# Moving the small softmax steps of the router, and the reciprocals of the attention normalisers, from VectorE to ScalarE and GpSimd

## The chip, the cores and the metric

The kernel runs on one core of one Trainium2 chip. The metric is the device time of one execution in microseconds, as the median of three runs. All data are float32 apart from a few constant and scratch tiles in bfloat16. Engine names as the profile writes them: PE is TensorE, PEld its weight loads, DVE is VectorE, ACT is ScalarE, POOL is GpSimd, SP is SyncE, which issues the DMAs.

## The reference

One block of a vision transformer over 64 images, 198 tokens each (196 patches, a token and a class token), width 128:

```python
h = tokens(x) @ W + b + pos                      # 14x14 patches, 198 rows per image
h = h + attention(layernorm(h))                  # 8 heads of 16
h = h + ffn(layernorm(h))                        # 16 experts

# attention: the 26 largest scores of each row only
attn = einsum('bhle,bhse->bhls', Q, K) / scale
topv, top_idx = top_k(attn, 26)
attn_w = zeros_like(attn).at[..., top_idx].set(softmax(topv))
out = einsum('bhls,bhse->bhle', attn_w, V)

# ffn: each expert takes the 24 tokens of an image with the largest affinity
affinity = softmax(x @ gate_weight, axis=-1)     # over the 16 experts
gating, index = top_k(affinity.T, 24)
x_e = gelu(x[index] @ w1 + b1) @ w2 + b2
out[index] += gating * x_e
```

Two softmaxes matter here. The one over the 26 kept scores needs 1 / (sum of 26 exponentials) for every row of every head. The one over the 16 logits of the router is computed for each token.

## The kernel before

Two images form a group, and there are 32 groups. A group's attention scores, 8 heads x 198 rows x 2 images, are laid out as 25 tiles of 128 rows x 198 columns. The program is a software pipeline written out by hand: `all_steps` runs 36 steps on each engine, and in step k each engine works on stages of several groups at once. `s.runs(lag)` and `s.group(lag)` name the group that is `lag` steps behind: lag 0 embeds and projects, lag 1 scores the 25 tiles and finds their top values, lag 2 finishes the attention, lag 3 routes tokens to experts, lag 4 runs the experts and writes out. A step has 25 slots t, one for each tile. Every engine executes its list in the order in which the code writes it, and semaphores join the engines; nothing reorders at run time.

On VectorE a step is made of units, a first one of three tiles and eleven of two (`UNITS`). In each unit, four rounds r find eight maxima of each tile (`found`, MAX8, line 730) and knock them out (`take`, a MATCH_VALUE_LOAD and a MATCH_REPLACE8, line 741). The small work of other lags stands in two hooks: `between` after the MAX8s of a round, `after` behind its replacements. The lines that the change touches there:

- `lmax` (line 777, slot 1, lag 3): maximum of the 16 logits, read from PSUM `pO`, of 4 x 99 tokens
- `lsh` (line 753, slot 2): logits less maximum; ScalarE then makes `lex` (line 1006) of it by one Exp
- `lsum` (line 781, slot 3): sum of `lex`; `linv` (line 760, slot 4): its reciprocal. GpSimd then multiplies them into `aff` (line 572), TensorE transposes `aff` into the free rows of score tile 8 (line 1104), where VectorE's MAX8 of tile 8 finds the top tokens on the way
- `rinv` (line 770, slot 4, lag 2): reciprocal of the 25 columns of sums in `topex`. GpSimd spreads it in slot 7 to `rtail` (line 559) and `rwide` (line 562), and TensorE broadcasts these in slot 10

ScalarE makes in each unit `nmax`, the negated maxima (line 1022), and `ex`, the exponentials of the scores (line 1030); in slot 2 also the exponential of `topex` (line 1001) and `lex`. GpSimd multiplies `ex` by the mask `left` into `prob` (line 630) two slots behind. `left`, `ex` and `prob` have 5 buffers, so VectorE's first replacement of tile n waits for the `prob` of tile n - 5. TensorE scores the tiles in pairs into two PSUM banks, `pS`, and may score a pair when the exponentials of the pair two before are made.

Of the kernel before, what the change touches and what calls it, by code (L numbers as in the profile page):

```python
# [15 lines left out]
def vit_block(nc, x, cls_tok, tok_W, tok_b, tok_token, tok_pos, Wq, bq, Wk, bk, Wv, bv, Wo, bo,  # L16
# [4 lines left out]
    ALU = mybir.AluOpType  # L21
# [56 lines left out]
    with ExitStack() as ctx:  # L78
# [53 lines left out]
        topex = sb("topex", [128, T, 32])  # L132
        rinv = sb("rinv", [128, T])
        rtail = sb("rtail", [128, G, L - 192])
        rwide = sb("rwide", [128, T, E])
# [24 lines left out]
        rstd2 = sb("rstd2", [LC, 5, R])  # L160
        lmax = sb("lmax", [LC, R])
        lsh = sb("lsh", [LC, R, NX])
        lex = sb("lex", [LC, R, NX])
# [73 lines left out]
        topex_made = sem("topex_made")  # L237
        sum_step = sem("sum_step")
        inv_made = sem("inv_made")
        tail_inv_made = sem("tail_inv_made")  # L240
        rwide_made = sem("rwide_made")
# [21 lines left out]
        logit_done = sem("logit_done")  # L263
        lmax_made = sem("lmax_made")
        lsh_made = sem("lsh_made")
        lex_made = sem("lex_made")
        lsum_made = sem("lsum_made")
        linv_made = sem("linv_made")
# [163 lines left out]
        def _(pool):  # L432
# [80 lines left out]
            def gather(g, lo, hi, part):  # L513

                pool.wait_ge(top_found[3], g * T + hi)
                pool.wait_ge(nmax_made, g * T + hi)
                pool.wait_ge(sum_step, 5 * g)
                pool.tensor_tensor(topex[:, lo:hi, :], top[:, lo:hi, 0:32],
                                   nmax[:, lo:hi].rearrange("p (t a) -> p t a", a=1).broadcast_to([128, hi - lo, 32]),
                                   ALU.add).then_inc(gathered, 1)  # L520
# [10 lines left out]
            def body(s):  # L531
                for t in range(T):
# [19 lines left out]
                    if t == 7 and s.runs(2):  # L552

                        g = s.group(2)
                        if s.known() and g == 0:
                            pool.wait_ge(sel_made, 3)
                        pool.wait_ge(inv_made, g + 1)
                        pool.wait_ge(ri_done, past(g))
                        pool.tensor_tensor(rtail[:, :, :], tail_sel[:, :, :],
                                           rinv[:, TAIL:TAIL + 1].rearrange("p (a b) -> p a b", b=1)  # L560
                                           .broadcast_to([128, G, L - 192]), ALU.mult).then_inc(tail_inv_made, 1)
                        pool.tensor_scalar(rwide[:, :, :],
                                           rinv[:, :].rearrange("p (n a) -> p n a", a=1).broadcast_to([128, T, E]),
                                           1.0, None, ALU.mult).then_inc(rwide_made, 1)
# [72 lines left out]
        def _(dve):  # L637
# [105 lines left out]
            def between(s, t):  # L743
# [3 lines left out]
                if t == 20 and s.k == 0:  # L747
                    mask_first_queries()
                if t == 2 and s.runs(3):
                    g = s.group(3)  # L750
                    dve.wait_ge(lmax_made, g + 1)
                    dve.wait_ge(lex_made, past(g))
                    dve.tensor_tensor(lsh[:, :, :], pO[0:LC, 0:R * NX].rearrange("p (r e) -> p r e", r=R),
                                      lmax[:, :].rearrange("p (r a) -> p r a", a=1).broadcast_to([LC, R, NX]),
                                      ALU.subtract).then_inc(lsh_made, 1)
                if t == 4 and s.runs(3):
                    g = s.group(3)
                    dve.wait_ge(lsum_made, g + 1)
                    dve.wait_ge(aff_made, past(g))
                    dve.reciprocal(linv[:, :], lsum[:, :]).then_inc(linv_made, 1)  # L760

            def after(s, t):

                if t == 4 and s.runs(2):

                    g = s.group(2)
                    dve.wait_ge(sum_step, 5 * g + 5)
                    dve.wait_ge(tail_inv_made, g)
                    dve.wait_ge(rwide_made, g)
                    dve.reciprocal(rinv[:, :], topex[:, :, 0]).then_inc(inv_made, 1)  # L770

                if t == 1 and s.runs(3):
# [3 lines left out]
                    dve.wait_ge(logit_done, g + 1)  # L776
                    dve.tensor_reduce(lmax[:, :], lg, axis=AX.X, op=ALU.max).then_inc(lmax_made, 1)
                if t == 3 and s.runs(3):
                    g = s.group(3)
                    dve.wait_ge(lex_made, g + 1)  # L780
                    dve.tensor_reduce(lsum[:, :], lex[:, :, :], axis=AX.X, op=ALU.add).then_inc(lsum_made, 1)

# [30 lines left out]
        def _(act):  # L813
# [36 lines left out]
            def others(s, t):  # L850
# [151 lines left out]
                if t == 2 and s.runs(3):  # L1002
                    g = s.group(3)
                    act.wait_ge(lsh_made, g + 1)
                    act.wait_ge(aff_made, past(g))
                    act.activation(lex[:, :, :], lsh[:, :, :], ACT.Exp).then_inc(lex_made, 1)
                if t == 13 and s.runs(4):
# [31 lines left out]
        def _(pe):  # L1039
# [84 lines left out]
            def body(s):  # L1124
                for t in range(T):
# [83 lines left out]
                    if 8 <= t < 12 and s.runs(2):  # L1209

                        p, g = s.parity(2), s.group(2)
                        if t == 8:
                            pe.wait_ge(lsh_made, past(g))
                            pe.wait_ge(pt_copied, (g + 1) * PAIRS)
# [161 lines left out]
```

## Time and profile before

| | before |
|---|---|
| median of 3 runs | 2153.58 us (2151.69 to 2154.45) |
| the profiled execution | 2154.44 us, of which the span is 2152.7 us |
| DVE busy | 2001.5 us (93%) |
| PE busy | 1903.5 us (88%) |
| POOL busy | 1361.3 us (63%) |
| ACT busy | 1162.8 us (54%) |

Times inside the trace count from the start of the span. Busy time of an engine is the time in which at least one of its instructions is under way. VectorE's instructions overlap: each has a duration from its own start to its own end, and the next can start before that end. What one of them costs in an engine that never rests is therefore read from the distance of starts, and not from the duration. In a timeline a row that ends in x2 or x3 is a run of that many equal instructions, with the time from the start of the first to the end of the last.

### The profile page before, as it was taken

The numbers are of one execution on the slowest core, as the hardware profiler recorded it, in microseconds if no ns is written. First come the engines' busy times: TensorE is split into PE (matmuls) and PEld (weight loads), VectorE is DVE, ScalarE is ACT, GpSimd is POOL, SyncE is SP. The second block draws the span as 40 slices with busy tenths as digits, with TensorE's granted clock in tenths as the row PEclk, the third lists the DMA queues.
The fourth block names the chain that finished last, engine by engine and source line by source line (L and its number), as shares of the span: only waits on it lengthen the run. The fifth ranks groups of instructions, "written<-read, shape, count | busy, mean of one in ns | idle before, by whom it ended". The sixth has DMA issues, their size and how long they took to land.

```text
span 2152.7 us, 51649 instructions
## 1 busy us (share of the span) xinstructions
PE 1903.5 (88%) x13675; PEld 1588.6 (74%) x13675; DVE 2001.5 (93%) x10019; ACT 1162.8 (54%) x4044; POOL 1361.3 (63%) x2148
## 2 busy tenths in 40 slices
PE   3677888998988989999998999999999999999898
PEld 3456777777877777787777777877777787777777
DVE  1899999999999999999999999999999999999910
ACT  1344556565565555555556555555656556555432
POOL 3244676766666667667676766667676666666652
PEclk8678999999999899998999999998999899998765
DMA  9643234434323445443344444323444433340000
GB/s 138 78 57 48 38 48 64 64 64 53 56 45 46 59 64 64 56 58 42 48 54 64 64 62 55 51 43 47 64 64 64 54 53 46 48 57 13 5 5 8
DMA packets 152685, 113.60 MB, mean 53 GB/s; under 512 B 13562, under 2 KB 148072, under 8 KB 152392
## 3 DMA queue, kind: packets, MB, share of 16 engines
q1 hardware_dynamic: 152392, 110.30, 38.0%
q8 instruction: 110, 1.80, 0.4%
q14 instruction: 183, 1.50, 0.3%
HBM read 90.98 MB, written 6.49 MB: 45 GB/s over the span
## 4 chain that ended last, share of the span: by engine, by line
DVE 83%; issue 8%; PE 4%; POOL 1%; SPq 1%; DMA 1%; DVEq 1%; ACT 0%; POOLq 0%
DVE left L741 45%; DVE top L730 35%; DVE idxu L688 2%; PE pD L1119 1%; SPq L375 1%; DMA X<-in_x_dram 1%; POOL prob L630 1%; PE pD L1334 1%; DVE rinv L770 0%; PE pA L1049 0%; POOL hotG L605 0%; DVEq L722 0%; PE pO L1220 0%; PE pD L1321 0%; DVEq L738 0%
## 5 line engine op out<-in xcount | busy, mean ns | idle before, releaser
L630 POOL TENSOR_TENSOR prob<-left,ex 128x198 f32<-128x198 f32 x800 | 475.8, 606 | 542.5 <-DVE left L741 396.4
L741 DVE MATCH_REPLACE8 left<-top,left 128x198 f32<-128x198 f32 x2400 | 805.1, 337 | 0.2 <-issue 0.2
L730 DVE MAX8 top<-left 128x8 f32<-128x198 f32 x2400 | 729.8, 341 | 0.0
L1030 ACT ACTIVATE ex<-pS,nmax 128x198 f32<-128x198 f32 x800 | 296.0, 423 | 197.4 <-DVE left L741 193.6
L1346 PE MATMUL pT<-ident,prob 128*99 128x128 f32 x1600 | 356.8, 310 | 33.3 <-POOL prob L630 33.0
L1022 ACT ACTIVATE nmax<-top 128x2 f32<-128x2 f32 (+1 forms) x384 | 79.1, 206 | 561.5 <-issue 483.7
L1346 PEld LDWEIGHTS pT<-ident,prob 128*99 128x99 f32 x1600 | 243.7, 183 | 134.0 <-issue 65.6
L1087 PE MATMUL pS<-KT,QM 128*128 128x198 f32 x1024 | 267.9, 387 | 68.4 <-ACT ex L1030 67.6
L1049 PE MATMUL pA<-tokWT,X 126*99 126x128 f32 (+1 forms) x1280 | 282.2, 366 | 27.5 <-DMA X<-in_x_dram 27.5
L1049 PEld LDWEIGHTS pA<-tokWT,X 126*99 126x99 f32 (+1 forms) x1280 | 266.9, 283 | 29.4 <-DMA X<-in_x_dram 15.2
L741 DVE MATCH_REPLACE8 left<-top,pS 128x198 f32<-128x198 f32 x800 | 272.1, 342 | 0.0
L621 POOL TENSOR_SCALAR hotS<-tok_iota,slotv 96x198 f32<-96x198 f32 x256 | 264.9, 1036 | 0.0
L1087 PEld LDWEIGHTS pS<-KT,QM 128*128 128x128 f32 x1024 | 192.9, 221 | 81.1 <-ACT ex L1030 79.9
L730 DVE MAX8 top<-pS 128x8 f32<-128x198 f32 x800 | 245.6, 344 | 6.7 <-PE pS L1087 6.6
L1299 PE MATMUL pD<-hotG,xn 99*128 99x384 f32 x256 | 142.2, 648 | 77.1 <-POOL hotG L605 77.0
L605 POOL TENSOR_SCALAR hotG<-idxb,row_tok 99x384 f32<-99x384 f32 x128 | 157.8, 1242 | 81.0 <-ACT idxb L957 77.6
L864 ACT ACTIVATE PT<-pT 99x256 f32<-99x256 f32 (+1 forms) x576 | 177.3, 368 | 29.9 <-PE pT L1346 28.7
L741 DVE MATCH_VALUE_LOAD left<-top,left 128x8 f32 x2400 | 157.5, 66 | 0.1
L1299 PEld LDWEIGHTS pD<-hotG,xn 99*128 99x128 f32 x256 | 54.4, 242 | 126.7 <-POOL hotG L605 110.4
L1119 PEld LDWEIGHTS pD<-XG,w1s 128*128 128x128 f32 x1024 | 144.3, 213 | 2.2 <-issue 0.2
L1119 PE MATMUL pD<-XG,w1s 128*128 128x48 f32 x1024 | 145.7, 290 | 0.0
L1119 PEld LDWEIGHTS pD<-HID,w2s 128*128 128x128 f32 x1024 | 141.6, 209 | 0.9
(179 smaller groups left out, 3273.5 us busy)
## 6 DMA issues: line engine op xcount, KB each, us to landing
X<-in_x_dram SPq DMA_DIRECT2D x192, 150.1 KB
X<-in_x_dram SPq DMA_DIRECT2D x192, 149.3 KB
X<-in_x_dram SPq DMA_DIRECT2D x192, 148.5 KB
HR<-Hs SPq DMA_DIRECT2D x32, 198.0 KB
out_dram<-Y SPq DMA_DIRECT2D x32, 198.0 KB
QM<-QT SPq DMA_DIRECT2D x248, 24.8 KB, 1.9
PT<-in_L_tok_W_dram SPq DMA_DIRECT2D x1, 294.0 KB, 3.0
PT<-in_L_ffn_b_dram SPq DMA_DIRECT2D x6, 8.0 KB
```

The source lines that it names most:

```text
L605: pool.tensor_scalar(hotG[:, 2 * i + c, :], idxb[:, :], row_tok[:, c:c + 1], None, ALU.is_equal).then_inc(hotG_made, 1)
L621: pool.tensor_scalar(hotS[:, i, c, :], tok_iota[:, :], slotv[:, 0, i, c:c + 1], slotv[:, 1, i, c:c + 1], ALU.is_equal, ALU.mult).then_inc( ...
L630: pool.tensor_tensor(prob[:, q.buf, :], left[:, q.buf, :], ex[:, q.buf, :], ALU.mult) \
L730: dve.max(top[:, q.t, at:at + 8], src).then_inc(top_found[r], 1)
L741: dve.match_replace(left[:, q.buf, :], what, src, TAKEN).then_inc(taken[r], 1)
L864: ins = act.activation(dst[:, m.img, c, first:last + 1, 0:128], src[:, sides, c, :], ACT.Relu, scale=1.0 / TAKEN)
L1030: act.activation(ex[:, q.buf, :], pS[q.bank][:, q.cols], ACT.Exp, bias=nmax[:, q.t:q.t + 1]) \
L1049: ins = pe.matmul(dst, src, tokWT[0:kp, part, :], start=part == 0, stop=False)
L1087: pe.matmul(dst[:, 0:L], qm[:, q.img, q.head, 0:128], k[:, q.img, :], start=True, stop=True) \
L1119: ins = pe.matmul(pD[a][:, G * CAP * n:G * CAP * (n + 1)], w[:, e, :], rhs, start=False, stop=n == NX // 2 - 1)
L1299: ins = pe.matmul(pD[i][:, 0:SLOTS], xn2[s.parity(3)][:, 2 * i + c, :], hotG[:, 2 * i + c, :], start=c == 0, stop=c == 1)
L1346: ins = pe.transpose(pT[m.bank][0:LC, at:at + 128], prob[:, m.buf, LC * c:LC * c + LC], ident[:, :])
```

## The change

The router's softmax: VectorE now writes the negated maximum (`nlmax`), and ScalarE makes the exponentials straight from PSUM, one call for each of the 4 chunks of 16 logits, with `nlmax` as the bias and the sum as the accumulated output. `lsh` and `lsum` on VectorE are gone; `linv` stays. The attention normalisers: the `rinv` reciprocal on VectorE is gone. ScalarE makes exp(-ln(sum)) in slot 5, and GpSimd makes one Newton step of it in slot 7, three small instructions ahead of `rtail`.

```diff
@@ gpsimd @@
                 pool.wait_ge(sum_step, 5 * g)
+                pool.wait_ge(inv_step, 3 * g)
                 pool.tensor_tensor(topex[:, lo:hi, :], top[:, lo:hi, 0:32],
...
                         pool.wait_ge(inv_made, g + 1)
                         pool.wait_ge(ri_done, past(g))
+                        pool.tensor_tensor(rfix[:, :], rinv[:, :], topex[:, :, 0], ALU.mult).then_inc(inv_step, 1)
+                        pool.wait_ge(inv_step, 3 * g + 1)
+                        pool.tensor_scalar(rfix[:, :], rfix[:, :], -1.0, 2.0, ALU.mult, ALU.add).then_inc(inv_step, 1)
+                        pool.wait_ge(inv_step, 3 * g + 2)
+                        pool.tensor_tensor(rinv[:, :], rinv[:, :], rfix[:, :], ALU.mult).then_inc(inv_step, 1)
+                        pool.wait_ge(inv_step, 3 * g + 3)
                         pool.tensor_tensor(rtail[:, :, :], tail_sel[:, :, :],
@@ vector @@
-                if t == 2 and s.runs(3):
-                    g = s.group(3)
-                    dve.wait_ge(lmax_made, g + 1)
-                    dve.wait_ge(lex_made, past(g))
-                    dve.tensor_tensor(lsh[:, :, :], pO[0:LC, 0:R * NX].rearrange("p (r e) -> p r e", r=R),
-                                      lmax[:, :].rearrange("p (r a) -> p r a", a=1).broadcast_to([LC, R, NX]),
-                                      ALU.subtract).then_inc(lsh_made, 1)
                 if t == 4 and s.runs(3):
                     g = s.group(3)
-                    dve.wait_ge(lsum_made, g + 1)
+                    dve.wait_ge(lex_made, g + 1)
                     dve.wait_ge(aff_made, past(g))
                     dve.reciprocal(linv[:, :], lsum[:, :]).then_inc(linv_made, 1)
...
-                if t == 4 and s.runs(2):
-
-                    g = s.group(2)
-                    dve.wait_ge(sum_step, 5 * g + 5)
-                    dve.wait_ge(tail_inv_made, g)
-                    dve.wait_ge(rwide_made, g)
-                    dve.reciprocal(rinv[:, :], topex[:, :, 0]).then_inc(inv_made, 1)
...
                     dve.wait_ge(logit_done, g + 1)
-                    dve.tensor_reduce(lmax[:, :], lg, axis=AX.X, op=ALU.max).then_inc(lmax_made, 1)
-                if t == 3 and s.runs(3):
-                    g = s.group(3)
-                    dve.wait_ge(lex_made, g + 1)
-                    dve.tensor_reduce(lsum[:, :], lex[:, :, :], axis=AX.X, op=ALU.add).then_inc(lsum_made, 1)
+                    dve.wait_ge(lex_made, past(g))
+                    dve.tensor_reduce(nlmax[:, :], lg, axis=AX.X, op=ALU.max, negate=True).then_inc(nlmax_made, 1)
@@ scalar @@
-                    act.wait_ge(lsh_made, g + 1)
+                    act.wait_ge(nlmax_made, g + 1)
                     act.wait_ge(aff_made, past(g))
-                    act.activation(lex[:, :, :], lsh[:, :, :], ACT.Exp).then_inc(lex_made, 1)
+                    for r in range(R):
+                        ins = act.activation(lex[:, r, :], pO[0:LC, r * NX:r * NX + NX], ACT.Exp,
+                                             bias=nlmax[:, r:r + 1], accum_out=lsum[:, r:r + 1])
+                    ins.then_inc(lex_made, 1)
+                if t == 5 and s.runs(2):
+                    g = s.group(2)
+                    act.wait_ge(sum_step, 5 * g + 5)
+                    act.wait_ge(tail_inv_made, g)
+                    act.wait_ge(rwide_made, g)
+                    act.activation(rlog[:, :], topex[:, :, 0], ACT.Ln).then_inc(log_made, 1)
+                    act.wait_ge(log_made, g + 1)
+                    act.activation(rinv[:, :], rlog[:, :], ACT.Exp, scale=-1.0).then_inc(inv_made, 1)
@@ tensor @@
                         if t == 8:
-                            pe.wait_ge(lsh_made, past(g))
+                            pe.wait_ge(lex_made, past(g))
```

How the lists of instructions move. VectorE in slots 0 to 5 of one step, before (MAX and MATCH_REPLACE are the rounds of the tiles; a number such as x3 counts equal rows):

```order
L777 TENSOR_REDUCE lmax<-pO 99x4
L730 MAX top<-left 128x8 x3
L753 TENSOR_TENSOR lsh<-pO,lmax 99x64
L741 MATCH_REPLACE left<-top,left 128x198 x3
...
L781 TENSOR_REDUCE lsum<-lex 99x4
L730 MAX top<-left 128x8 x2
L760 RECIPROCAL linv<-lsum 99x4
L741 MATCH_REPLACE left<-top,left 128x198 x2
L730 MAX top<-left 128x8 x2
L741 MATCH_REPLACE left<-top,left 128x198 x2
L770 RECIPROCAL rinv<-topex 128x25
L730 MAX top<-pS 128x8 x2
```

The same stretch of VectorE's list in the changed kernel:

```order
L771 TENSOR_REDUCE nlmax<-pO 99x4
L738 MAX top<-left 128x8 x3
L749 MATCH_REPLACE left<-top,left 128x198 x3
...
L738 MAX top<-left 128x8 x2
L761 RECIPROCAL linv<-lsum 99x4
L749 MATCH_REPLACE left<-top,left 128x198 x2
L738 MAX top<-left 128x8 x2
L749 MATCH_REPLACE left<-top,left 128x198 x2
L738 MAX top<-pS 128x8 x2
```

Three instructions have left the list, and the rounds of the tiles stand as they stood. ScalarE from slot 2 to slot 6, before:

```order
L1001 ACTIVATE topex<-topex 128x800
L1006 ACTIVATE lex<-lsh 99x64
L1022 ACTIVATE nmax<-top 128x2
L1030 ACTIVATE ex<-pS,nmax 128x198 x2
L868 ACTIVATE PT<-pT 99x2x2x64 x2
L864 ACTIVATE PT<-pT 99x128 x2
L1022 ACTIVATE nmax<-top 128x2
L1030 ACTIVATE ex<-pS,nmax 128x198 x2
L982 ACTIVATE XG<-pD 128x8x2x24
L864 ACTIVATE PT<-pT 99x2x128 x2
```

And in the changed kernel:

```order
L992 ACTIVATE topex<-topex 128x800
L998 ACTIVATE lex,lsum<-pO,nlmax 99x16 x4
L1024 ACTIVATE nmax<-top 128x2
L1032 ACTIVATE ex<-pS,nmax 128x198 x2
L859 ACTIVATE PT<-pT 99x2x2x64 x2
L855 ACTIVATE PT<-pT 99x128 x2
L1024 ACTIVATE nmax<-top 128x2
L1032 ACTIVATE ex<-pS,nmax 128x198 x2
L973 ACTIVATE XG<-pD 128x8x2x24
L1006 ACTIVATE rlog<-topex 128x25
L1008 ACTIVATE rinv<-rlog 128x25
L855 ACTIVATE PT<-pT 99x2x128 x2
```

The one `lex` has become four, ahead of `nmax` and `ex` of tiles 3 and 4, and `rlog` and `rinv` stand behind `XG`. No table load of ScalarE is added or moved: both lists hold 65.

## Rows read from the trace of the kernel before

**Rows 1.** The page: busy time, and the chain that ended last.

```profile
PE 1903.5 (88%) x13675; PEld 1588.6 (74%) x13675; DVE 2001.5 (93%) x10019; ACT 1162.8 (54%) x4044; POOL 1361.3 (63%) x2148
...
DVE 83%; issue 8%; PE 4%; POOL 1%; SPq 1%; DMA 1%; DVEq 1%; ACT 0%; POOLq 0%
```

**Rows 2.** Busy time by stretch: from, to, length; then us (count) by engine, PE clock.

```profile
184.00:2047.00 1863.00, 1701.85 (x12642) 1424.42 (x12641) 1859.61 (x9334) 1070.72 (x3742) 1253.00 (x1964) 0.92 0.39 52
```

**Rows 3.** Groups by line, VectorE: count, busy us, mean ns, idle before.

```profile
L770 DVE RECIPROCAL rinv<-topex 128x25 f32<-128x25 f32 x32 | 9.4, 294 | 2.4 <-POOL topex L528 2.4
...
L781 DVE TENSOR_REDUCE lsum<-lex 99x4 f32<-99x64 f32 x32 | 6.4, 199 | 7.4 <-ACT lex L1006 7.4
L753 DVE TENSOR_TENSOR lsh<-pO,lmax 99x64 f32<-99x64 f32 x32 | 6.3, 196 | 0.1
```

**Rows 4.** Timeline of VectorE, slots 1 to 5 of one step: start, length, what.

```profile
1117.11 0.88 DVE L730 MAX8 top<-left 128x8 f32<-128x198 f32 x3
1117.92 0.19 DVE L753 TENSOR_TENSOR lsh<-pO,lmax 99x64 f32<-99x64 f32 x1
1118.04 0.07 DVE L741 MATCH_VALUE_LOAD left<-top,left 128x8 f32 x1
...
1123.26 0.20 DVE L781 TENSOR_REDUCE lsum<-lex 99x4 f32<-99x64 f32 x1
1123.38 0.61 DVE L730 MAX8 top<-left 128x8 f32<-128x198 f32 x2
1123.92 0.15 DVE L760 RECIPROCAL linv<-lsum 99x4 f32<-99x4 f32 x1
...
1125.84 0.29 DVE L770 RECIPROCAL rinv<-topex 128x25 f32<-128x25 f32 x1
1126.07 0.56 DVE L730 MAX8 top<-pS 128x8 f32<-128x198 f32 x2
1126.55 0.06 DVE L741 MATCH_VALUE_LOAD left<-top,pS 128x8 f32 x1
```

**Rows 5.** Waits: who waited for whom, total us, times, longest.

```profile
DVE lmax L777 <- PE pO L1257: 31.4, 1, 31.4
...
DVE top L730 <- PE pS L1087: 6.6, 3, 5.6
```

**Rows 6.** Timeline of ScalarE in the same step, slots 2 to 5.

```profile
1121.20 0.26 ACT L1006 ACTIVATE lex<-lsh 99x64 f32<-99x64 f32 x1
1121.54 0.21 ACT L1022 ACTIVATE nmax<-top 128x2 f32<-128x2 f32 x1
1122.21 0.74 ACT L1030 ACTIVATE ex<-pS,nmax 128x198 f32<-128x198 f32 x2 [0.46 <-DVE left L741]
...
1128.01 0.49 ACT L982 ACTIVATE XG<-pD 128x384 f32<-128x384 f32 x1
```

**Rows 7.** Timeline of ScalarE near the end: accumulating calls; Ln and Exp.

```profile
2074.04 0.28 ACT L963 ACTIVATE H<-pO 99x128 f32<-99x128 f32 x1
...
2074.29 0.29 ACT L963 ACTIVATE H<-pO 99x128 f32<-99x128 f32 x1
...
2082.26 0.30 ACT L846 ACTIVATE rstd<-rstd,eps_col 99x4 f32<-99x4 f32 x1
2082.59 0.20 ACT L848 ACTIVATE rstd<-rstd 99x4 f32<-99x4 f32 x1
```

**Rows 8.** Timeline of GpSimd: small chained steps near the end.

```profile
2083.17 0.20 POOL L503 TENSOR_SCALAR rstd<-rstd 99x4 f32<-99x4 f32 x1
2083.45 0.20 POOL L505 TENSOR_TENSOR rstd<-rstd 99x4 f32<-99x4 f32 x1
```

**Rows 9.** Timeline of GpSimd in the step of rows 4, slot 7.

```profile
1129.81 0.20 POOL L559 TENSOR_TENSOR rtail<-tail_sel,rinv 128x12 f32<-128x12 f32 x1
```

**Rows 10.** Timeline of TensorE and VectorE, slot 7 of an earlier step.

```profile
1067.69 0.33 PE L1104 MATMUL pS<-ident,aff 99*32 99x99 f32 x2
...
1068.35 0.62 DVE L730 MAX8 top<-pS 128x8 f32<-128x198 f32 x2
```

More of the change, by code:

```diff
@@ L133, in vit_block @@
         rinv = sb("rinv", [128, T])
+        rlog = sb("rlog", [128, T])
+        rfix = sb("rfix", [128, T])
         rtail = sb("rtail", [128, G, L - 192])
@@ L160, in vit_block @@
         rstd2 = sb("rstd2", [LC, 5, R])
-        lmax = sb("lmax", [LC, R])
-        lsh = sb("lsh", [LC, R, NX])
+        nlmax = sb("nlmax", [LC, R])
         lex = sb("lex", [LC, R, NX])
@@ L238, in vit_block @@
         sum_step = sem("sum_step")
+        log_made = sem("log_made")
         inv_made = sem("inv_made")
+        inv_step = sem("inv_step")
         tail_inv_made = sem("tail_inv_made")
@@ L263, in vit_block @@
         logit_done = sem("logit_done")
-        lmax_made = sem("lmax_made")
-        lsh_made = sem("lsh_made")
+        nlmax_made = sem("nlmax_made")
         lex_made = sem("lex_made")
-        lsum_made = sem("lsum_made")
         linv_made = sem("linv_made")
```

## The prediction

> **What bounds the kernel now.** I read the page first: VectorE is busy for 2001.5 of 2152.7 us, and 83% of the chain that ended last is VectorE's [rows 1]. A mean over the span does not say that VectorE is the limit everywhere, so the second view is busy time by stretch. From 184 to 2047 us VectorE works 1859.61 of 1863.00 us, 99.8%; TensorE 91%, GpSimd 67%, ScalarE 57% [rows 2]. That stretch holds 30 steps, so a step lasts 62.1 us and a tile, of 25, takes 2.5 us. The third view is the list of waits: VectorE waits 31.4 us for the logits, but once, and 6.6 us for scores, in three pieces [rows 5]. A wait that occurs once belongs to filling or emptying the pipeline, not to the steps. So in the 30 steps nothing but VectorE's own list of instructions sets the pace, and a change is worth what it does to that list, as long as the other engines stay ahead. Behind 2047 us the tiles are over and TensorE leads.
>
> **What goes from VectorE, and what it is worth.** Three instructions of a step go: `lsh`, `lsum` and `rinv`. Their durations are 196, 199 and 294 ns [rows 3], but VectorE overlaps its instructions, so the durations are not the price. I read distances of starts [rows 4].
> - `lsh`: from its start, 1117.92, to the next load, 1118.04, is 0.12 us. Without it the load would start at 1117.92.
> - `lsum`: 1123.26 to 1123.38, 0.12 us.
> - `rinv`: 1125.84 to 1126.07 is 0.23 us. But the two MAX8 behind it then need 0.48 us to the next load (1126.07 to 1126.55), where two MAX8 behind `lsum` need 0.54 us (1123.38 to 1123.92). So 0.06 us of it comes back, and 0.17 is its price.
>
> Together 0.41 us for a step. Of the 32 calls of each, the last ones fall behind the tiles, where VectorE idles: `lsh` and `lsum` count 30 times, `rinv` 31 times. 30 x 0.24 + 31 x 0.17 = 7.2 + 5.3 = 12.5 us. The bounds of this term are nothing, if VectorE comes to wait for as much, and 22.1 us, the sum of the three durations in rows 3.
>
> The Trainium skill has a rule that would make it the upper one. "VectorE: DVE Perf Modes", section "The DRAIN you can't avoid", says that after a VectorE instruction the next one does not start until the pipe is empty; it adds that an instruction that is not held starts earlier. By the first half the whole durations would be saved; by rows 4, where MAX8 of 0.88 us for three leave 0.81 us to the next start, the second half applies.
>
> **What stays on VectorE.** `nlmax` takes the place of `lmax`, the same reduction with its sign turned. The trace has no such one; the nearest row is the reduction `lsum`, and I take no difference. At worst the sign costs as much as another small instruction, 0.12 x 30 = 3.7 us; at best a reduction is as cheap as now. It now also waits for the `lex` of the group before, which is a step old. `linv` stays and waits for `lex` instead of `lsum`.
>
> **What ScalarE gets, slot 2.** One `lex` with 0.34 us to the next start (1121.20 to 1121.54) [rows 6] becomes four calls with bias and accumulated sum. The nearest row is the accumulating copy out of PSUM of 128 columns: its calls start 0.25 us apart (2074.04, 2074.29) [rows 7]. I take 1.0 us for four; the lower bound is the 0.34 us of now, the upper one four durations of 0.28 us each with as much again for reading the sum, 2.2 us. The Trainium skill ("ScalarE: Activation LUTs", section "What ACT_TABLE_LOAD costs") gives about 280 ns for a short call with a pointer bias and an overlap of 93 ns between neighbours. By it four calls would be an estimated 0.9 us, and the sum the same.
>
> Who waits for this? First `linv`, in VectorE's own order: all tile work stands behind it. The sums are there at 1121.20 + 1.0 + 0.25 = 1122.45. VectorE arrives at 1123.92 less the 0.24 us saved ahead of it, 1123.68. So 1.2 us are left, and at the upper bound of 2.2 us VectorE just meets it, 1123.65. Second, `nmax` and `ex` of tiles 3 and 4 stand behind the four calls: `nmax` moves from 1121.54 to 1122.2, and `ex`, which until now waited for VectorE until 1122.21 [rows 6], to about 1122.6, 0.4 us later. GpSimd needs them in slot 5, two slots of about 1.6 us ahead of slot 7, which it enters at 1129.81 [rows 9], so near 1126.6. That covers it.
>
> **What ScalarE gets, slot 5.** Ln and Exp of 25 columns stand behind `XG`, which ends at 1128.50 [rows 6]. The nearest pair is Ln 0.30 us with Exp starting 0.33 us behind it, 0.20 us long [rows 7]: `rinv` is ready at 1129.03. Before, it was ready at 1126.13 [rows 4]. GpSimd asks for it at 1129.81 [rows 9], so it still does not wait, with 0.8 us left. `ex` of the next unit comes 2 us later. No table load is added, both functions already run one behind the other.
>
> **What GpSimd gets, slot 7.** Three small dependent instructions. Such ones start 0.28 us apart [rows 8], 0.85 us in all, between 0.6 (three durations of 0.20) and 1.2 us. `rtail` moves to 1130.7 and `rwide` and the `prob` of tile 5 move as far. The `prob` of tile 5 is wanted by VectorE for tile 10, five tiles of 2.5 us behind the start of tile 5 at 1126.07, near 1138.5; with 1.2 us for the spread and 0.6 for itself it ends near 1132.6. TensorE wants `rwide` in slot 10. Both are covered, and GpSimd, at 67%, makes the 0.85 us good in the same step.
>
> **What is late next.** TensorE sets off in a step behind the exponentials of the first unit, ahead of all that is removed, so VectorE gains 0.41 us on it by slot 7. There VectorE needs the transposed affinities. The narrowest of 30 places has them at 1067.69 + 0.33 = 1068.02, and VectorE starts tile 7 at 1068.35 [rows 10]: 0.33 us. Two more groups have the like, the rest 0.5 to 1.7 us. In three groups VectorE then waits 0.1 to 0.15 us: 0.4 us in all, which I take off. Emptying the pipeline costs no more or less, since TensorE leads there and the four calls of `lex` end before GpSimd is free to use them. The sum is 12.5 - 0.4 = 12.1 us.
>
> **The time.** The profiled execution took 2154.44 us, 0.9 us above the median of the three runs. 2154.44 - 12.1 = 2142.3, and against the median 2153.58 - 12.1 = 2141.5. I forecast 2141.5 us.
>
> **Rivals.**
> - Whole durations are saved. For it: each instruction that goes also frees its own tail. Against it: the distances in rows 4. It gives 2153.6 - 22.1 = 2131.5 us. Chance 0.06.
> - TensorE takes part of it back. Its start in slot 3 does not move, `ex` of tiles 3 and 4 is 0.4 us later, and VectorE's lead of 0.41 us meets the affinities at tile 7 in more groups than three. For it: TensorE is at 91% [rows 2] and 0.33 us is a narrow place [rows 10]. Against it: it waited long enough in 27 groups. If half of the groups lost 0.3 us, that is 4.5 us back: 2146 us. Chance 0.11.
> - Slower: VectorE waits at `linv` for ScalarE. If the four calls start 0.75 us apart instead of 0.25, the sums are there at 1121.20 + 3.0 + 0.25 = 1124.45, and VectorE, with all tile work behind it, waits 0.77 us in each step. Net of the 0.41 us it loses 0.36 us x 30 = 11 us: 2165 us. It starts to cost at 0.56 us a call and to make the kernel slower at 0.66 us. Against it: rows 7, 0.25 us for a wider call of the same kind. Chance 0.04.
> - That the change does not do what it says: the lists show all three instructions gone and no table load new, so I give it nothing of its own.
>
> **Chances and range.** The forecast itself has 0.79, with 2139 to 2144 as its own range. What a measurement of this kernel can tell from no change is 0.2%, 4.3 us, so faster means under 2149.3. The forecast, the first rival and most of the second lie there: 0.92 faster. Between 2149.3 and 2157.9, where the sign of `nlmax` and losses at TensorE would have to add up, 0.05. Slower 0.03. The range for 8 in 10 is 2138.5 to 2146.5: it reaches to the second rival above and takes in one more microsecond of noise than the three runs show below.
>
> **What would show it.** In the changed kernel VectorE should be busy to over 99.5% between the first and the last steps, a step should be 0.41 us shorter, and VectorE's list of waits should show no wait at `linv` in the steps. The four calls of `lex` should start 0.25 us apart; `rinv` should be made near its slot 5 and GpSimd should not wait for it. TensorE's row for affinities should be a releaser of tile 7 in a few groups, with 0.1 us each. If VectorE's share falls in the steps, its waits name the step that was wrong. If it stays full and the step is over 0.6 us shorter, durations were the price; if under 0.3 us, then what is left behind got longer.

## The result, and the profile after

The changed kernel takes 2143.68 us (median of 5 runs, 2141.94 to 2144.54), the kernel before 2153.58 us (5 runs, 2151.69 to 2156.25). The ratio is 0.9951, with a 95% interval from 0.9941 to 0.9962: 9.9 us less, where 12.1 were forecast. In microseconds the interval is 8.2 to 12.7 less, so the 2.2 us that are missing are not clear of the noise. The time lies inside the range, and the main mechanism is there, but in the profiled execution one term of the sum, what TensorE takes back, is far larger than forecast.

| | before | after |
|---|---|---|
| median | 2153.58 us | 2143.68 us |
| span of the profiled execution | 2152.7 us | 2142.0 us |
| DVE busy | 2001.5 us | 1988.0 us |
| ACT busy | 1162.8 us | 1203.4 us |
| POOL busy | 1361.3 us | 1383.6 us |

The page of the changed kernel, with the two lines that answer to [rows 1]:

```profile
PE 1903.8 (89%) x13675; PEld 1596.2 (75%) x13675; DVE 1988.0 (93%) x9923; ACT 1203.4 (56%) x4332; POOL 1383.6 (65%) x2244
...
DVE 73%; PE 8%; issue 8%; POOL 2%; DVEq 1%; ACT 0%; POOLq 0%
```

VectorE has lost 96 instructions and 13.5 us of busy time. Its share of the chain that ended last has fallen from 83% to 73%, and TensorE's has doubled from 4% to 8%. A chain that passes over to another engine in the middle of the span is a hint that the first engine waited there. It is no more than a hint: a version shown further below, in which VectorE has no such wait, has 77% and 5%. The stretch of the steps, as in [rows 2]:

```profile
184.00:2036.00 1852.00, 1703.69 (x12628) 1433.57 (x12627) 1844.95 (x9231) 1105.78 (x4001) 1273.21 (x2054) 0.92 0.39 53
```

VectorE now stands still for 7.0 us of it, and before for 3.4. The waits of VectorE in the changed kernel, beside [rows 5]; the columns are total us, times, longest:

```profile
DVE nlmax L771 <- PE pO L1259: 32.3, 1, 32.3
...
DVE linv L761 <- ACT lex L998: 9.1, 2, 4.6
...
DVE top L738 <- PE pS L1106: 2.3, 4, 1.0
DVE top L738 <- PE pS L1093: 1.2, 1, 1.2
```

The last two lines are new. They are the part of the gain that is given back. L1106 is the transposed affinities in tile 8's free rows, waited for at tile 7 in four steps. L1093 is a score of a half tile, waited for once in the last step that has tiles. The wait at `linv` is of the two steps behind the tiles, where VectorE has nothing else to do.

What went right can be seen in VectorE's timeline, in a step without such a wait:

```profile
1359.60 0.88 DVE L738 MAX8 top<-left 128x8 f32<-128x198 f32 x3
1360.41 0.06 DVE L749 MATCH_VALUE_LOAD left<-top,left 128x8 f32 x1
...
1366.16 0.15 DVE L761 RECIPROCAL linv<-lsum 99x4 f32<-99x4 f32 x1
...
1427.99 0.15 DVE L761 RECIPROCAL linv<-lsum 99x4 f32<-99x4 f32 x1
```

Between the three MAX8 and the load there is no `lsh` any more: the load starts 0.81 us behind them, where in [rows 4] `lsh` started and the load came 0.12 later. From one `linv` to the next is the length of a step, 61.83 us. The same two rows of the kernel before:

```profile
1373.14 0.15 DVE L760 RECIPROCAL linv<-lsum 99x4 f32<-99x4 f32 x1
...
1435.40 0.15 DVE L760 RECIPROCAL linv<-lsum 99x4 f32<-99x4 f32 x1
```

62.26 us, so a step without waits is 0.43 us shorter (0.42 by the 61.84 us of most steps); 0.41 were forecast.

Now a step in which VectorE waits. Its timeline, from its first MAX8 to that of tile 7:

```profile
1231.08 0.89 DVE L738 MAX8 top<-pS 128x8 f32<-128x198 f32 x3
...
1247.86 0.34 DVE L749 MATCH_REPLACE8 left<-top,left 128x198 f32<-128x198 f32 x1
1249.18 0.64 DVE L738 MAX8 top<-pS 128x8 f32<-128x198 f32 x2 [0.98 <-PE pS L1106]
```

TensorE in the same step, the scores of slot 3 and the affinities of slot 7:

```profile
1234.61 1.53 PE L1089 MATMUL pS<-KT,QM 128*128 128x198 f32 x4
...
1248.29 0.33 PE L1106 MATMUL pS<-ident,aff 99*32 99x99 f32 x2
```

And the stretch ahead (from, to, length; busy us of PE, PEld, DVE, ACT and POOL; clock, DMA share, GB/s):

```profile
1225.50:1239.00 13.50, 13.50 (x61) 13.17 (x61) 13.50 (x69) 7.98 (x18) 7.00 (x10) 0.51 0.01 3
```

The step after it, TensorE and then VectorE:

```profile
1296.46 0.94 PE L1089 MATMUL pS<-KT,QM 128*128 128x198 f32 x4 [1.47 <-ACT ex L1032]
...
1309.56 0.33 PE L1106 MATMUL pS<-ident,aff 99*32 99x99 f32 x2
```

```profile
1293.99 0.89 DVE L738 MAX8 top<-pS 128x8 f32<-128x198 f32 x3
...
1311.04 0.62 DVE L738 MAX8 top<-pS 128x8 f32<-128x198 f32 x2
```

In the second step TensorE waits for the first exponentials and starts the scores of slot 3 at 2.47 us behind VectorE's first MAX8; VectorE reaches tile 7 at 1311.04, 1.15 us behind the end of the affinities. In the first the clock is at 0.51, the 1.2 GHz level, from 1225.5 to 1239.0. TensorE is busy for all of the 13.50 us and starts the same scores 3.53 us behind VectorE's first MAX8, 1.06 us later than in the other step. The rest of its list up to the affinities takes 13.7 us instead of 13.1. The affinities end at 1248.62. VectorE's list would have brought it to tile 7 at 1248.13; it starts at 1249.18, after 0.98 us of standing idle.

The other waits at tile 7 go the same way. In the 24 us up to the end of the affinities the granted clock was 0.72 in the two steps with the longest waits (0.98 and 0.65 us) and 0.79 in the two others (0.49 and 0.23 us). No step at 0.86 or above waits. In the kernel before, no step between the first and the last one with tiles is below 0.79, and its three narrowest margins, 0.33 to 0.36 us, are in the steps at 0.79.

### The profile page after: what moved, and what is told of

It reads as the page before. It is cut to its first block, busy times and chain, and to the rows that moved or that the text cites. A ratio compares the mean times of both kernels' runs of the same rounds, so it can differ in the third digit from the quotient of the medians.

```text
span 2142.0 us, 52001 instructions
## 1 busy us (share of the span) xinstructions
PE 1903.8 (89%) x13675; PEld 1596.2 (75%) x13675; DVE 1988.0 (93%) x9923; ACT 1203.4 (56%) x4332; POOL 1383.6 (65%) x2244
## 4 chain that ended last, share of the span: by engine, by line
DVE 73%; PE 8%; issue 8%; POOL 2%; DVEq 1%; ACT 0%; POOLq 0%
DVE left L749 40%; DVE top L738 31%; PE pD L1121 3%; DVE idxu L696 2%; PE pA L1051 1%; PE pS L1089 1%; POOL prob L638 1%; PE pT L1348 1%; PE pD L1336 1%; PE pO L1222 0%; POOL hotG L613 0%; PE pD L1323 0%; PE pO L1259 0%; DVEq L730 0%; DVEq L746 0%
## 5 line engine op out<-in xcount | busy, mean ns | idle before, releaser
L1301 PE MATMUL pD<-hotG,xn 99*128 99x384 f32 x256 | 132.0, 606 | 83.2 <-POOL hotG L613 83.1
L1121 PEld LDWEIGHTS pD<-XG,w1s 128*128 128x128 f32 x1024 | 153.2, 224 | 2.8 <-issue 1.2
L1121 PE MATMUL pD<-XG,w1s 128*128 128x48 f32 x1024 | 154.0, 301 | 0.0
L1301 PEld LDWEIGHTS pD<-hotG,xn 99*128 99x128 f32 x256 | 49.4, 224 | 132.7 <-POOL hotG L613 120.8
```

Source lines behind the costliest of these rows:

```text
L1121: ins = pe.matmul(pD[a][:, G * CAP * n:G * CAP * (n + 1)], w[:, e, :], rhs, start=False, stop=n == NX // 2 - 1)
L1301: ins = pe.matmul(pD[i][:, 0:SLOTS], xn2[s.parity(3)][:, 2 * i + c, :], hotG[:, 2 * i + c, :], start=c == 0, stop=c == 1)
```

## The experiments

Two theories stood at the start. A: a VectorE instruction is worth the distance of starts, and part of the gain is given back at tile 7, where TensorE is the later one. B: whole durations are saved and something else is lost. Further rivals are named where a run could tell them apart.

**Only the router's half.** `rinv` goes back to VectorE, and GpSimd's Newton step is left out with it.

```diff
+                if t == 4 and s.runs(2):
+                    ...
+                    dve.reciprocal(rinv[:, :], topex[:, :, 0]).then_inc(inv_made, 1)
...
-                    act.activation(rlog[:, :], topex[:, :, 0], ACT.Ln).then_inc(log_made, 1)
-                    act.wait_ge(log_made, g + 1)
-                    act.activation(rinv[:, :], rlog[:, :], ACT.Exp, scale=-1.0).then_inc(inv_made, 1)
```

> The changed kernel with the reciprocal rinv back on VectorE, so that only lsh and lsum are gone. Theory A (an instruction of VectorE is worth the distance of starts, and TensorE takes part of VectorE's lead back at tile 7): 30 x 0.25 = 7.5 us less than before, 0 to 2 us of it taken back, so 5.5 to 7.5 us faster; a step without waits is 0.25 us shorter, near 62.01 us. Rival B (whole durations are saved, and the missing part is lost elsewhere): a step is 0.40 us shorter, near 61.86. Rival C (the two halves of the change only pay together): no difference from before.

Measured: 2145.62 us against 2153.77, ratio 0.9964 (0.9951 to 0.9977). Two `linv` in the steps:

```profile
1365.23 0.15 DVE L754 RECIPROCAL linv<-lsum 99x4 f32<-99x4 f32 x1
1427.23 0.15 DVE L754 RECIPROCAL linv<-lsum 99x4 f32<-99x4 f32 x1
```

A step of 62.00 us, 0.26 less than before. Whole durations would have made it 0.40. B falls here. The time, 8.2 us less, is just over the upper end of what A said. There is no wait at tile 7.

**Only the reciprocals' half**, on top of the kernel before:

```diff
-                    dve.reciprocal(rinv[:, :], topex[:, :, 0]).then_inc(inv_made, 1)
...
+                    act.activation(rlog[:, :], topex[:, :, 0], ACT.Ln).then_inc(log_made, 1)
+                    act.wait_ge(log_made, g + 1)
+                    act.activation(rinv[:, :], rlog[:, :], ACT.Exp, scale=-1.0).then_inc(inv_made, 1)
...
+                        pool.tensor_tensor(rfix[:, :], rinv[:, :], topex[:, :, 0], ALU.mult).then_inc(inv_step, 1)
...
```

> The kernel before with only rinv moved to ScalarE and GpSimd, lsh and lsum stay on VectorE. Theory A: 31 x 0.17 = 5.2 us less than before, 0 to 1.5 us taken back at tile 7, so 3.7 to 5.2 us faster; a step without waits is 0.17 us shorter, near 62.09 us. Rival B (whole durations): 0.29 us a step, near 61.97. Rival D (GpSimd's Newton step delays prob or rwide until somebody waits): a new wait of VectorE on GpSimd, and less than 3 us.

Measured: 2148.64 us against 2153.77, ratio 0.9979 (0.9970 to 0.9988), 5.1 us less.

```profile
1432.78 0.15 DVE L771 RECIPROCAL linv<-lsum 99x4 f32<-99x4 f32 x1
1494.89 0.15 DVE L771 RECIPROCAL linv<-lsum 99x4 f32<-99x4 f32 x1
```

A step of 62.11 us here, 62.10 in most: 0.16 less than before, and not the 0.29 of the duration. The halves add up: 0.26 + 0.16 = 0.42 us in a step. Their times add up to 13.3 us, and the whole change has 9.9. The difference of 3.4 us is not clear of noise, since the first half by its interval has 5.0 to 10.6 us and the second 2.6 to 6.5. In this profile no line of the waits names the affinities at tile 7 or GpSimd, so rival D falls. VectorE waits once in the steps, 1.0 us for the score of a half tile in the last step with tiles. So the wait in that step does not need the whole change.

**TensorE earlier at tile 7.** Of the 24 pieces of the embedding, 14 instead of 18 stand ahead of slot 7, once in the changed kernel and once in the kernel before:

```diff
-    EMBED = (0, 0, 0, 6, 4, 4, 4, 4, 2)
+    EMBED = (0, 0, 0, 5, 3, 3, 3, 5, 5)
```

> The changed kernel with TensorE's 24 pieces of embedding spread otherwise over slots 3 to 8: 5,3,3,3,5,5 instead of 6,4,4,4,4,2, so that 14 instead of 18 of them stand ahead of the affinities in slot 7. TensorE gets there some 1.6 us earlier. Theory A: the waits of VectorE at tile 7, 2.7 us in the profile of the changed kernel, are gone, and the time is 2 to 3 us less than the changed kernel's, near 2141. Rival E (those waits come from exponentials of tiles 3 and 4 that are late behind the four calls of lex, or from elsewhere): the waits stay and the time is that of the changed kernel, 2143.7.

> The kernel before with the same other spread of the embedding, nothing else. Theory A: VectorE hardly waits at tile 7 in the kernel before, so within 0.5 us of it. Rival F (the other spread is better by itself, for instance in filling and emptying the pipeline): 2 us or more faster. The difference of this run and e3 is the price of the three instructions without waits: 12.7 us by theory A, 22 us by whole durations.

Measured: the changed kernel so 2140.27 us, 0.9947 (0.9931 to 0.9964), over 6 runs of 2136.9 to 2146.2; the kernel before so 2153.47 us, 1.0003 (0.9993 to 1.0012). By itself the other spread gives nothing that can be measured (from 1.5 us less to 2.6 us more), and with it the three instructions are worth 2153.47 - 2140.27 = 13.2 us, which the interval of the first run lets vary by some 3.5 us either way. (The expectation spoke of 2.7 us of waits at tile 7; the row of the changed kernel has 2.3.) In the changed kernel's waits the line of the affinities is gone; one wait for a half tile's score is left, at 947.94 us, in a step whose granted clock ahead of tile 7 was 0.72:

```profile
DVE top L738 <- PE pS L1093: 0.6, 1, 0.6
```

One number of mine was wrong: TensorE does not come 1.6 us earlier in every step. In the step of the row below its affinities end at 1244.46 and VectorE's tile 7 starts at 1246.08, 1.6 us, where the changed kernel has 1.15 us in the good step shown above. Ahead of them TensorE now waits for GpSimd's `prob` (columns: start, length, what, and in brackets the idle time before it and what ended that):

```profile
1240.60 0.46 PE L1348 MATMUL pT<-ident,prob 128*99 128x128 f32 x2 [0.49 <-POOL prob L638]
```

What the spread mends is the steps at the low clock. By the profile of its second run, in the next experiment, the margin at tile 7 in steps with a granted clock of 0.79 is 1.26 to 1.68 us, where the changed kernel has 0.36 to 0.43 us or waits; in steps at 1.00 it is 1.7 us, where the changed kernel has 1.3. The steps at the low clock are the ones that counted.

**The same once more, beside the changed kernel.**

> The changed kernel with the later embedding once more, beside the changed kernel on the same chip. Theory A: waits at tile 7 near nothing, where the changed kernel has 1 to 3 us of them; 1 to 3 us less than it. Rival F (e3 was lucky): no less.

> The changed kernel for the third time, as the one that the two others of this call are held against. Theory A: 9 to 12 us less than before; 1 to 3 us of waits at tile 7.

> The changed kernel once more, for a second profile and to stand beside the others on one chip. Theory A: steps without waits at 61.84 us; waits of VectorE at tile 7 of 2 to 4 us in all, again in steps where TensorE's half-clock stretches fall into slots 0 to 6, though not of need in the same steps; 9 to 11 us less than before. Rival E (the waits were a chance of one profile): under 0.5 us of waits at tile 7 and 12 us or more less than before.

Measured: with the later embedding 2140.21 us (5 runs, 2140.05 to 2140.39), 0.9935 (0.9922 to 0.9949); the changed kernel, run beside it, 2145.08 us (2142.53 to 2145.93), 0.9960 (0.9946 to 0.9973). The two do not overlap, and the difference of 4.9 us is more than the 1 to 3 expected. The 8.6 us less than before are under the 9 to 12 that I had put down. In an earlier series, `e5_after_again`, the changed kernel had 2141.08 us, 0.9939 (0.9925 to 0.9952), 11.9 us less. Over all runs the medians are 2143.7 us (15 runs) and 2140.2 us (11). So the other spread is a version that beats both kernels, by about 3 us against the changed one. The waits that it removes do not account for all of this: see the two profiles below.

The second and the third profile of the changed kernel have the wait at tile 7 again, in steps at a clock of 0.79 each time, but shorter than the first. Both are below what was expected (2 to 4 and 1 to 3 us):

```profile
DVE top L738 <- PE pS L1106: 0.7, 2, 0.5
```

```profile
DVE top L738 <- PE pS L1106: 0.4, 2, 0.2
```

The lengths of the 30 steps, from the first `nlmax` (or `lmax`) to the thirty-first, tell how much of the total lies in them. These are the first and the thirty-first ones, before, after, and with the later embedding (second profile), each pair from its own trace:

```profile
182.86 0.21 DVE L777 TENSOR_REDUCE lmax<-pO 99x4 f32<-99x64 f32 x1
...
2047.47 0.20 DVE L777 TENSOR_REDUCE lmax<-pO 99x4 f32<-99x64 f32 x1
```

```profile
182.17 0.21 DVE L771 TENSOR_REDUCE nlmax<-pO 99x4 f32<-99x64 f32 x1
...
2038.46 0.22 DVE L771 TENSOR_REDUCE nlmax<-pO 99x4 f32<-99x64 f32 x1
```

```profile
180.90 0.22 DVE L771 TENSOR_REDUCE nlmax<-pO 99x4 f32<-99x64 f32 x1
...
2032.99 0.20 DVE L771 TENSOR_REDUCE nlmax<-pO 99x4 f32<-99x64 f32 x1
```

So the 30 steps take 1864.6, 1856.3 and 1852.1 us. In this profile with the later embedding all of the 12.5 us are saved, and in its first, which had the wait of 0.6 us, 11.6. The first profile of the changed kernel saves 8.3, the second and third, by the same two instructions, 11.4 and 11.7 (1853.2 and 1852.9 us). The halves by the same reading save 7.9 and 3.9 us. Rival E, that the waits are nothing but a chance of one profile, is half right: they are in each profile, but 2 to 4 us is the worst of three and not the rule. The first profile is the only one of the three with steps at 0.72 between the first and the last one with tiles. In the pair of profiles taken side by side the later embedding saves 0.8 us in the steps and 1.6 us ahead of them (its first `nlmax` starts at 180.9 us, that of the changed kernel at 182.5), so its gain in time is not the waits at tile 7 alone. Where the rest comes from was not shown.

**TensorE later at tile 7.**

```diff
-    EMBED = (0, 0, 0, 6, 4, 4, 4, 4, 2)
+    EMBED = (0, 0, 0, 8, 5, 5, 4, 1, 1)
```

> The changed kernel with the embedding moved the other way: 8,5,5,4,1,1 pieces in slots 3 to 8, so that 22 instead of 18 stand ahead of the affinities in slot 7; TensorE comes there 1.66 us later at full clock. Theory A: the affinities come 13.75 + 1.66 + 0.2 us behind TensorE's start in slot 3 on the mean, VectorE at 14.59, so it waits 1.0 us in each step: some 28 us above the changed kernel, near 2172. Rival E (the affinities at tile 7 are not what holds VectorE): within 2 us of the changed kernel.

Measured: 2166.18 us, ratio to before 1.0055 (1.0040 to 1.0070), 25.1 us above the changed kernel of the same series (2141.08 us), for 28 expected.

```profile
DVE top L738 <- PE pS L1106: 18.1, 18, 1.8
```

The wait has grown where it was to grow: 18 times, 1.0 us each. I had put a wait into all 30 steps, and 12 have none. Ten of those 12 are the steps in which the granted clock was 1.00 in the 24 us up to the affinities; their margin is 0.31 to 0.34 us, where the changed kernel has 1.3 at that clock. So TensorE comes 1.0 us later in them and not the 1.66 expected: part of its added work filled time in which it had stood idle.

**More work for ScalarE in slot 2.** The four calls of `lex` twice, then three times, the first ones into tiles that nobody reads:

```diff
+                    for r in range(R):
+                        act.activation(lexd0[:, r, :], pO[0:LC, r * NX:r * NX + NX], ACT.Exp,
+                                       bias=nlmax[:, r:r + 1], accum_out=lsumd0[:, r:r + 1])
                     for r in range(R):
                         ins = act.activation(lex[:, r, :], ...
```

> The changed kernel with the four calls of lex made twice, the first time into tiles that nobody reads; ScalarE is 1.0 us longer in slot 2. In the profile of the changed kernel VectorE comes to linv 1.33 us behind the last call. Theory A: 0.3 us are left, no wait, no change from the changed kernel (within 1 us). Rival G (ScalarE's slot 2 is what holds VectorE or TensorE back, through exponentials or evictions that come late): some us slower, with waits on ScalarE.

> The same with the four calls made three times; ScalarE is 2.0 us longer in slot 2. Theory A: VectorE now waits at linv in each step, 2.0 - 1.33 = 0.67 us, about 20 us over 29 steps, and the waits at tile 7 vanish, since VectorE comes there later: 17 us above the changed kernel, near 2161. Rival H (something hides this too): less than 5 us above it.

Measured: twice, 2143.59 us, 0.9951 (0.9934 to 0.9968), 2.5 us above the changed kernel of the same series, but at its first time of 2143.68 and with overlapping intervals; no wait at `linv` falls in the steps. Three times, 2172.95 us, 1.0086 (1.0070 to 1.0101), 31.9 us above it. The waits with three, and one of them in the timeline:

```profile
DVE linv L765 <- ACT lex L1008: 33.0, 31, 6.7
...
DVE top L742 <- PE pS L1116: 4.9, 7, 0.8
```

```profile
1132.74 0.18 DVE L765 RECIPROCAL linv<-lsum 99x4 f32<-99x4 f32 x1 [0.68 <-ACT lex L1008]
```

So the four calls that the change added are covered, and a like amount again makes no wait at `linv`; beyond 1.3 us VectorE pays. The wait at `linv` is 0.68 us in each of 28 steps and 0.75 in one, 19.8 us in all, for 20 expected. A step with this wait alone lasts 62.62 us, 0.78 more than 61.84, so 0.1 us of it is not seen as waiting. The other 13.2 of the 33.0 us lie in the two steps behind the tiles, where the changed kernel has 9.1. The 17 us expected of the whole did not come out: I had let the waits at tile 7 vanish, since VectorE comes later, but seven are there, of 0.7 us. They are not from a late `aff`, which GpSimd in the step shown has made by 1133.37, over 6 us ahead of its transpose. TensorE now waits for ScalarE's evictions of `pT`, which stand behind the calls and for which it does not wait within the steps of the changed kernel:

```profile
PE pT L1358 <- ACT PT L863: 19.2, 24, 1.5
```

The seven steps with a wait at tile 7 are exactly those in which this one is 1.4 to 1.5 us; in the 17 others it is 0.3 to 0.7. Here is one of the seven, and then the step behind it, which has no wait at tile 7:

```profile
1134.27 0.43 PE L1358 MATMUL pT<-ident,prob 128*99 128x128 f32 x2 [1.41 <-ACT PT L863]
...
1139.63 0.51 PE L1116 MATMUL pS<-ident,aff 99*32 99x99 f32 x2
```

```profile
1197.76 0.43 PE L1358 MATMUL pT<-ident,prob 128*99 128x128 f32 x2 [0.40 <-ACT PT L863]
...
1201.63 0.33 PE L1116 MATMUL pS<-ident,aff 99*32 99x99 f32 x2
```

Both start 1.53 us behind `linv`, so the eviction by itself does not set the two apart. From there to the end of the affinities TensorE needs 5.87 us at a granted clock of 0.71 in the first, and 4.20 us at 1.00 in the second. The 1.67 us between them use up the 1.0 us that VectorE leaves to TensorE in the other steps, and the rest is the wait: the low clock came behind the long idle time. Whether the idle time brought it about is not shown.

**No Newton step.**

```diff
-                        pool.tensor_tensor(rfix[:, :], rinv[:, :], topex[:, :, 0], ALU.mult).then_inc(inv_step, 1)
-                        ...
-                        pool.tensor_tensor(rinv[:, :], rinv[:, :], rfix[:, :], ALU.mult).then_inc(inv_step, 1)
```

> The changed kernel without the Newton step: GpSimd's three small instructions in slot 7 are left out, so rinv is what Ln and Exp give. Theory A: GpSimd's 0.9 us there is covered (rwide and prob are wanted microseconds later), so the time is the changed kernel's within 1 us, and steps without waits stay at 61.84 us. Rival D (the Newton step delays somebody): 2 us or more faster.

Measured: 2142.72 us, 0.9946 (0.9928 to 0.9963), between the medians of the changed kernel. That is 2.4 us under the changed kernel measured beside it (2145.08 us), but the intervals overlap, the step without waits stays at 61.84 us, and the 30 steps of its profile take 1854.5 us, not less than the changed kernel's 1852.9. GpSimd's three instructions cost nothing that can be told from noise.

## Why the prediction was right or wrong

**VectorE as the limit, and the distance of starts: right.** 0.12 + 0.12 + 0.17 was forecast; the halves measured 0.26 and 0.16, the whole 0.42 to 0.43. With hardly any waits the change was worth 13.2 us by the times, give or take some 3.5, and 12.5 by the steps of one profile (11.6 of the other), for 12.5 forecast. The trace so does not follow the first half of the rule in the Trainium skill's "VectorE: DVE Perf Modes", section "The DRAIN you can't avoid", by which the next instruction does not start until the pipe is empty. By whole durations a step would have become 0.69 us shorter.

**The turned sign of the reduction: right.** `nlmax` starts 0.13 us ahead of the MAX8 behind it (1359.47 and 1359.60 in the timeline), as `lmax` did.

**ScalarE, slot 2: right.** The four calls start 0.25 us apart, as in [rows 7], with 16 columns instead of 128:

```profile
1239.24 0.28 ACT L998 ACTIVATE lex<-pO,nlmax 99x16 f32<-99x16 f32 x1
1239.40 0.22 ACT L998 ACTIVATION_READ_ACCUMULATOR lex<-pO,nlmax 99x1 f32 x1
1239.49 0.29 ACT L998 ACTIVATE lex<-pO,nlmax 99x16 f32<-99x16 f32 x1
```

The calls of [rows 7] are copies without a bias, so two things changed at once, the width and the bias, and only their sum is seen to be nothing. From the first call to `nmax` behind the last is 1.0 us. A call of 0.28 us agrees with the Trainium skill ("ScalarE: Activation LUTs", section "What ACT_TABLE_LOAD costs"), which has about 280 ns for one with a pointer bias. Its overlap of 93 ns between neighbours is not seen here: with the read of the accumulator between them the next call starts 0.25 us behind, an overlap of 0.03. So the page's estimate of 0.9 us came out slightly low, at 1.0 measured. VectorE comes to `linv` 1.33 us behind the last call, 1.2 were forecast; the run with three times the calls shows what lies behind that.

**ScalarE, slot 5: right.** The Exp starts 0.29 us behind the Ln, for 0.33 forecast. In the step shown with a wait `rinv` is ready at 1246.19 and GpSimd takes it up at 1247.60, 1.4 us later, for 0.8 forecast.

**GpSimd, slot 7: right.** It waited once for `rinv`, for 1.5 us, at the end. Its three steps:

```profile
1247.60 0.25 POOL L561 TENSOR_TENSOR rfix<-rinv,topex 128x25 f32<-128x25 f32 x1
1247.94 0.22 POOL L563 TENSOR_SCALAR rfix<-rfix 128x25 f32<-128x25 f32 x1
1248.24 0.24 POOL L565 TENSOR_TENSOR rinv<-rinv,rfix 128x25 f32<-128x25 f32 x1
1248.56 0.21 POOL L567 TENSOR_TENSOR rtail<-tail_sel,rinv 128x12 f32<-128x12 f32 x1
```

0.96 us, for 0.85 forecast.

**"What is late next": the place right, the size wrong.** The term was 0.4 us. The profiled execution shows 2.3 us at tile 7 and 1.2 us in the last step with tiles, 3.5 in all; two further profiles show 0.7 and 0.4 us at tile 7, so there the number is near, partly by luck. Its sum was not even right by its own rule: margins of 0.33, 0.34 and 0.36 us against a lead of 0.41 leave 0.05 to 0.08 us each, 0.2 in all, and not 0.1 to 0.15. Three more things were wrong in how I got the 0.4.
- I took the narrowest of 30 margins in one trace, 0.33 us [rows 10], for the narrowest there is. It depends on where the half-clock stretches fall in a step, and this differs between executions of the same kernel: of three profiles one has steps at a granted clock of 0.72 ahead of tile 7 between the first step and the last one with tiles, and these two steps make 1.6 of its 2.3 us. Whether the shorter step also shifts them was not shown. A stretch of 13.5 us ahead of slot 3, as at 1225.5 us in the changed kernel, leaves the affinities 0.5 us behind VectorE (1248.62 against 1248.13).
- I took a margin of zero for the point of waiting. Where VectorE waits, it starts 0.2 us behind the end of the affinities in the trace, so a margin of 0.2 is already none. It is 0.21 us in three of the four waits at tile 7 and 0.56 in the one shown above (1248.62 to 1249.18); where the further 0.35 us of that one are from stays open. With it my margins of 0.33 to 0.49 us would have given an estimated 0.9 us.
- I looked at tile 7 alone, and the last step with tiles has its own clock.

**The rival that TensorE takes part of it back** was given a chance of 0.11 and a price of 4.5 us. In the first profile it is 3.5 us; in the others it is under 1 us. It was to come from half of the groups with 0.3 us each, and came from four steps and the last one. Between the forecast and this rival is what was measured.

**What stays open.** The waits explain 3.5 of the 4.2 us that the first profile has lost in its steps. But the times of three series (9.9, 11.9 and 8.6 us less than before) scatter by more than the waits of their profiles, and the series with the smallest gain has the profile with the shortest waits. So it is not shown that the waits are what parts 9.9 from 12.1 us. Ahead of the first step and behind the last, single profiles differ by more than that: the first `nlmax` of the changed kernel starts at 182.2, 185.5 and 182.5 us, and from the thirty-first to the end is 103.5, 103.5 and 105.3 us, where it is 105.2 before. No run was made to find out why.

## What to carry to other kernels

Where one engine is busy for over 99% of a stretch, price each of its small instructions by the distance of starts, in all the neighbours that it touches, not by its duration. Then subtract what the next engine takes back: list, for each place where the limiting engine could wait, the margin in every period, and treat one that is as narrow as the gain as already lost in the worst clock, not only in the worst period seen. Moving work of the second engine behind the narrow place cost one line here and brought about 3 us, part of them outside the waits that it was made for, though it brought nothing measurable before the first engine was made faster.

## What the runs showed of the hardware

- Three VectorE instructions of 0.20, 0.20 and 0.29 us among long ones cost 0.26 us for the first two together and 0.16 us for the third. Part of the third came back in the instruction behind it, which read PSUM.
- Accumulating ScalarE calls of 16 columns with a bias from memory start 0.25 us apart, as accumulating copies of 128 columns without one do, though each is a call of 0.28 us and a read of the accumulator of 0.22 us.
- In the changed kernel one half-clock stretch of 13.5 us on TensorE, in which it was busy throughout, cost VectorE 0.98 us in one step, at a place where in the step after it 1.15 us were to spare.
- In three profiles of the changed kernel all eight waits at tile 7 are in steps with a granted clock of 0.79 or less in the 24 us up to the affinities. In seven of the eight VectorE starts 0.20 to 0.21 us behind the end of TensorE's last matmul in the trace.
